# Second cross-attention of a two-layer gated block: scores in pairs with one pair of maxima, rows of maxima made by ScalarE, 24 first scores beside the mixture

### Which function is being tuned?

```python
q = _ln((x @ Wq + bq).reshape(b, s1, H, HD), qn_w, qn_b)        # H = 16, HD = 32
s = jnp.einsum('bhqd,bhkd->bhqk', q, k) * SCALE                  # 512 x 496 main keys
p = jax.nn.softmax(s, axis=-1)
ctx = einsum(p, v);  ctx_dca = the same over the last 16 keys, with their own softmax
out = (ctx + ctx_dca) @ Wo + bo
x = x + tanh(g_xattn[1]) * out
```

### What was edited?

- A unit's two scores always stand together, behind the turned scores. From score 24 on, one `two_maxima` takes the maxima of both banks in two instructions (128x2x496 and 128x2x16) where there were four. A pair of scores now waits for the maxima of the pair before.
- The row of maxima is written by ScalarE, its two halves behind the exponentials of two following units.
- 24 first scores are made beside the mixture (EARLY = 24, before 16): four after each of the first three down products of step 31, with `m_turn(0)` after the third. The transposes of the query tiles 4 to 7 move from behind the down products to between the scores 8 to 11, ahead of them. VectorE's maxima beside the up products are taken one product later.
- V is cleared by VectorE, right after the down products of step 30, no longer by GpSimd behind step 31's last low part.
- Query tile 6 goes to the free XS rows and tile 7 to the other half of SG0, so neither waits for a store. The first exponential function is asked for (a dummy of one column) ahead of the first row of maxima.
- Wo is split in halves on ScalarE and VectorE; the statistics of x are taken one tile at a time; `q_bias` is parted from its means; the side results stand behind the maxima in the units with u % 4 = 1; some side jobs stand at other units.

```diff
@@ beside_gates, beside_downs
-            return [("qs", 8 + f)] if b == 2 else []
+            return [("qs", 8 + f), ("qz", 4 + f)] if b == 2 else []
...
-            [("qz", 4 + q), ("qs", 12 + q)] if b == 2 else [])
+            [("qs", 12 + 4 * q + i) for i in range(4)] if b == 2 and q < 3 else []) + (
+            [("qm", 0)] if b == 2 and q == 2 else [])
@@ halves, empty
         if t in (5, 7):
-            return tuple(SG0[:, i, :].bitcast(f32r) for i in range(2)), {7: 5}.get(t)
-        return (TH[:, :], TL[:, :]), t - 2 if t in (6, 8) else t - 1 if t else None
+            return tuple(SG0[:, t - 5 + i, :].bitcast(f32r) for i in range(2)), None
+        if t == 6:
+            return XS_ROWS, None
+        return (TH[:, :], TL[:, :]), 4 if t == 8 else t - 1 if t else None
@@ first_mixture, product and dve
-            for kind, v in beside_ups(n, f):
+            for kind, v in beside_ups(n, f - 1) if f else ():
...
-                    for v in range(8, 12):
+                    for v in range(6, 12):
                         q_dve[0](e, v)
...
-                    if b == 2:
-                        q_dve[0](e, 12 + q)
+                    for kind, v in beside_downs(n, q):
+                        if kind == "qs":
+                            q_dve[0](e, v)
+                    if b == 2 and q == 0:
+                        q_dve[1](e, 0)
...
+                if b == 1:
+                    q_dve[2](e)
@@ mix
-            vs = list(vs)
+            for v in vs:
+                score(e, v)
             if c == 0:
-                while vs:
-                    score(e, vs.pop(0))
...
             for bank, at, w, start in parts:
-                if vs:
-                    score(e, vs.pop(0))
@@ score
-            if v >= 18:
-                e.wait_ge(s_max, 2 * (v - 1))
+            if v >= EARLY + 2:
+                e.wait_ge(s_max, maxed(v - 2))
@@ pe
-            side_job(e, "m", 0)
-            for v in range(16, 18):
-                score(e, v)
...
-                    for v in [*range(18, 24), *next_scores(u)]:
+                    for v in next_scores(u):
@@ act
+            e.activation(gs[0][:, 1, 0:1], mhalf[:, 0:1], ACT.Exp)
+            row_of_maxima(e, 0, 0)
+            row_of_maxima(e, 0, 1)
...
+                for hf in range(2):
+                    for i in jobs_of(u - 1 - hf, "m"):
+                        if i > LAST_BESIDE_QUERIES:
+                            row_of_maxima(e, i, hf)
+                    for i in jobs_of(u - 2 - hf, "m"):
+                        if i <= LAST_BESIDE_QUERIES:
+                            row_of_maxima(e, i, hf)
+                if u in (1, 3):
+                    e.wait_ge(*ld_wo(16))
+                    at = slice(u - 1, u + 1)
+                    e.activation(Wo[0][:, at, :], WOB[:, at, :], ACT.Copy).then_inc(wo_h, 1)
@@ new on VectorE
+        def two_maxima(e, v):
+            s, i = divmod(v, 16)
+            h, q = divmod(i, 4)
+            e.wait_ge(s_mm, v + 2)
+            for t, (lo, hi) in enumerate(((0, 496), (496, 512))):
+                e.tensor_reduce(MX[s % 2][:, q:q + 2, h, t], PS[:, SBANK:SBANK + 2, lo:hi], axis=X_,
+                                op=ALU.max).then_inc(s_max, 1)
+
+        def whole_values(e):
+
+            e.wait_ge(moe0["g_mm"], 128)
+            for i in range(3):
+                e.memset(V[i][:, 3:5, :], 0.0).then_inc(made_v.sem, 1)
@@ row_of_maxima
-            e.tensor_copy(QS[s % 3][96:112, :, at],
-                          PS[96:112, side["m", s], at].unsqueeze(1).to_broadcast([16, 4, 256])).then_inc(m_row, 1)
+            e.activation(QS[s % 3][96:112, :, at], PS[96:112, m_bank(s), at].unsqueeze(1).to_broadcast([16, 4, 256]),
+                         ACT.Copy).then_inc(m_row, 1)
@@ pool
-            e.wait_ge(moe0["g_mm"], 128)
-            for i in range(3):
-                e.memset(V[i][:, 3:5, :], 0.0).then_inc(made_v.sem, 1)
```

More of the change, by code:

```diff
@@ L822, in flamingo @@
     XW = [XWB[:, 512 * i:512 * i + 512] for i in range(2)]
-    XS = tuple(XSB[:, h, :].rearrange("p (c t) -> p c t", c=4)
-                for h in range(2))
+    XS_ROWS = tuple(XSB[:, h, :] for h in range(2))
+    XS = tuple(x.rearrange("p (c t) -> p c t", c=4) for x in XS_ROWS)
     QW = [STG0[1][:, 512 * i:512 * i + 512] for i in range(4)]
@@ L865, in q_taken @@
             e.wait_ge(s_max, 2 * t + 2)
+        elif kind == "qm":
+            e.wait_ge(m_row, 2)
         else:
@@ L926, in q_high @@
         elif t:
-            e.wait_ge(moe0_u_mul, 128)
+            empty(e, t)
         e.wait_ge(st_y, t + 1)
@@ L932, in flamingo, with qx_stat, qx_means @@
     q_dve = []
[L934 to L937, removed]
+    EARLY = 24
+    def qx_stat(e, k):
+        e.wait_ge(moe0_d_x, 16 * 7 + k + 1)
+        e.bn_stats(st[:, k, :], X[:, k, :]).then_inc(x_st, 1)
+    def qx_means(e, b):
         for k in range(4 * b, 4 * b + 4):
@@ L1090, in first_mixture @@
         ahead = {x: turns[i - 8] for i, x in enumerate(turns) if i >= 8}
-        q_bank.update((x, i) for x, i in bank.items() if x[0] in q_pe or x[0] == "qs")
+        q_bank.update((x, i) for x, i in bank.items() if x[0] in q_pe or x[0] in ("qs", "qm"))
         lasts = {i: x for x, i in bank.items()}
@@ L1730, in side_jobs @@
                 jobs.append(("m", s + 1))
-            if b and 8 * g + k in (3, 7, 8, 9):
-                jobs.append(("o", 4 * (b - 1) + (3, 7, 8, 9).index(8 * g + k)))
+            if b and 8 * g + k in (1, 6, 9, 10):
+                jobs.append(("o", 4 * (b - 1) + (1, 6, 9, 10).index(8 * g + k)))
             if u == NU - 1:
@@ L1814, in sp, with m_bank @@
             four_front["shared"](e)
-        q_pe["qs"] = lambda e, v: score(e, v)
-        q_dve.append(lambda e, v: maximum(e, v))
+        q_pe["qs"], q_pe["qm"] = lambda e, v: score(e, v), lambda e, s: m_turn(e, s)
+        q_dve.extend((lambda e, v: maximum(e, v), lambda e, s: maxima_split(e, s), lambda e: whole_values(e)))
+        def m_bank(s):
+            return side["m", s] if s else q_bank["qm", 0]
         def m_turn(e, s):
@@ L1822, in m_turn @@
             for q in range(4):
-                last = e.matmul(PS[96:112, side["m", s], q * P:(q + 1) * P],
+                last = e.matmul(PS[96:112, m_bank(s), q * P:(q + 1) * P],
                                 MN[:, 8 * q:8 * q + 8, :].rearrange("p a b -> p (a b)"), ident[:, :], start=True,
@@ L2042, in o_add, with side_results @@
                                    ALU.add).then_inc(o_x, 1)
[L2044 to L2049 removed]
+        def side_results(e, u):
+            for t in jobs_of(u - 1, "o"):
+                o_add(e, t)
+            for t in jobs_of(u - 1, "qx"):
+                qx_low(e, t)
+            for t in jobs_of(u - 1, "qq"):
+                q_bias(e, t)
+        def dve(e):
             for u in range(NU + 1):
                 s, k = divmod(u, 8)
[L2052 to L2053 removed]
+                before = u % 4 != 1
                 for t in jobs_of(u - 1, "hl"):
                     h_read(e, t, PS[:, side["hl", t], 0:8])
[L2056 to L2064 removed]
+                if before:
+                    side_results(e, u)
                 if u < NU:
[L2066 to L2067 removed]
+                    for v in next_scores(u)[::2]:
+                        two_maxima(e, v)
                     if k == 3 and s + 1 < NG:
                         maxima_split(e, s + 1)
[L2070 to L2071 removed]
                 if u and u % 4 == 0:
+                    sums_out(e, u // 4 - 1)
                     reciprocals(e, u // 4 - 1)
+                if not before:
+                    side_results(e, u)
+                for t in jobs_of(u - 1, "qq"):
+                    q_means(e, t)
                 for t in jobs_of(u + 1, "qx"):
```

115 lines of the change are left out of this document (59 added, 56 removed).

### What does the profiler show before the change?

How to read it: one execution, slowest core, us unless ns; L and a number is a source line. 1 busy time by engine, 2 the same in 40 slices (tenths; PEclk the granted TensorE clock), 3 DMA queues, 4 the chain that set the end, 5 groups by cost and what they waited for, 6 DMA issues and landing times. The chain is left out here.

```text
span 2150.1 us, 29825 instructions
## 1 busy us (share of the span) xinstructions
PE 2046.8 (95%) x11805; PEld 1596.7 (74%) x11805; DVE 1040.1 (48%) x1866; ACT 711.4 (33%) x1133; POOL 672.1 (31%) x660
## 2 busy tenths in 40 slices
PE   6998999999999999999999998899999999899995
PEld 4775787788888888888888886456555557799994
DVE  6766422212122222212213355776778774777666
ACT  5564512112121121211112222443445454255541
POOL 5454211111111111011111274253543323344526
PEclk9998999999999999999999998899999999999998
DMA  5132101003030120100101016233343320388857
GB/s 194 69 133 98 50 1 45 20 15 123 1 118 20 67 71 0 40 20 20 40 1 45 1 35 148 66 85 84 89 95 75 69 94 20 124 282 282 271 198 235
DMA packets 94330, 184.95 MB, mean 86 GB/s; under 512 B 9632, under 2 KB 34720, under 8 KB 91232
## 3 DMA queue, kind: packets, MB, share of 16 engines
q1 hardware_dynamic: 84640, 126.42, 19.6%
q0 software_dynamic: 9552, 56.63, 8.0%
HBM read 141.47 MB, written 54.13 MB: 91 GB/s over the span
## 5 line engine op out<-in xcount | busy, mean ns | idle before, releaser
L1541 POOL TENSOR_TENSOR ML<-MT,MH 128x512 fp32r<-128x512 f32 x128 | 164.9, 1292 | 790.8 <-ACT MH L1354 790.7
L1492 DVE SCALAR_TENSOR_TENSOR X<-PS,WT,X 128x512 f32<-128x512 f32 x128 | 96.0, 750 | 395.2 <-PE PS L57 394.8
L1354 ACT ACTIVATE MH<-MT 128x512 fp32r<-128x512 f32 x128 | 80.9, 632 | 511.8 <-DVE MT L1423 511.8
L55 PE MATMUL PS<-HH,Wg0h 128*128 128x512 f32 x512 | 201.3, 393 | 0.1
L55 PE MATMUL PS<-Wd0h,MH 128*128 128x512 f32 x512 | 199.7, 390 | 1.4 <-POOL ML L1541 1.4
L56 PE MATMUL PS<-HL,Wg0h 128*128 128x512 f32 x512 | 200.5, 392 | 0.0
L57 PE MATMUL PS<-HH,Wg0l 128*128 128x512 f32 x512 | 200.4, 391 | 0.0
L1423 DVE TENSOR_TENSOR MT<-PS,SG 128x512 f32<-128x512 f32 x128 | 88.4, 691 | 231.3 <-POOL ML L1541 160.1
L55 PE MATMUL PS<-HH,Wu0h 128*128 128x512 f32 x512 | 199.8, 390 | 0.0
L56 PE MATMUL PS<-HL,Wu0h 128*128 128x512 f32 x512 | 199.6, 390 | 0.0
L57 PE MATMUL PS<-HH,Wu0l 128*128 128x512 f32 x512 | 199.6, 390 | 0.0
(11 more groups left out here) (473 smaller groups left out, 4378.6 us busy)
## 6 DMA issues: line engine op xcount, KB each, us to landing
HH<-Kd SPq DMA_DIRECT2D x48, 256.0 KB, 4.2
HL<-Qd SPq DMA_DIRECT2D x48, 256.0 KB, 6.3
Od<-OB SPq DMA_DIRECT2D x46, 256.0 KB, 2.9
STG<-in_Wg SPq DMA_DIRECT2D x8, 1024.0 KB, 5.2
STG<-in_Wu SPq DMA_DIRECT2D x8, 1024.0 KB, 5.3
STG<-in_Wd SPq DMA_DIRECT2D x8, 1024.0 KB, 5.3
X<-in_x SPq DMA_DIRECT2D x16, 256.0 KB, 8.9
Vd<-VO SPq DMA_DIRECT2D x16, 256.0 KB, 2.0
```

Source lines behind the costliest of these rows:

```text
L55: e.matmul(out_, a_[0], b_[0], start=start, stop=False)
L1354: e.activation(M[0][:, f, :], MT[i % 2][:, :], ACT.Copy).then_inc(m_h, 1)
L1492: e.scalar_tensor_tensor(X[:, k, :], PS[:, bank["d", 4 * n + q], :], WT[:, k, x:x + 1], X[:, k, :], ALU.mult, ALU.add).then_inc(d_x, 1)
L1541: e.tensor_tensor(M[1][:, f, :], MT[i % 2][:, :], M[0][:, f, :].bitcast(f32), ALU.subtract).then_inc(m_l, 1)
```

### How long did it take before?

| | us |
|---|---|
| median of 3 runs (2156.4 to 2159.83) | 2158.96 |
| the profiled execution, its own time | 2151.84 |
| its span on the core | 2150.1 |
| TensorE busy in the span | 2046.8 (95%) |
| VectorE, ScalarE, GpSimd busy | 1040.1, 711.4, 672.1 |
| from the first turned scores of the second attention to the end of its unit work | about 1331.75 to 1786.73 |

### What did the forecast say?

TensorE was taken as the bound (busy 397.93 of 407.68 us at full clock from 1379.05 us). Savings of 24.7 + 26.4 + 7 = 58 us off the median of 2158.96 gave 2101 us, range 2087 to 2124.

### Faster or slower?

The kernel now needs 2.7% less time.

| | us |
|---|---|
| the changed kernel, median of 4 runs (2096.39 to 2101.87) | 2100.07 |
| the kernel before, median of 4 runs (2156.4 to 2161.09) | 2159.39 |
| ratio | 0.9725, 95% interval 0.9707 to 0.9742 |
| the profiled execution: own time, span | 2100.42, 2098.7 |

Predicted were 2101 us and 58 us less; measured are 2100 and 59.

A forecast was written before the change was run, and what follows sets the result against it.

The forecast's parts named there:

- The start: Start of the attention, to unit 9: unit 1 soon after unit 0, clock stays up, unit 9 at 1354.3; saves 24.7 us.
- The pairs: Units 9 to 115 on TensorE: 80 units with parted scores lose 0.33 us each; putting them together saves 26.4 us.
- The stalls: TensorE's waits in the steady part: 14.2 us of old ones go, 7 us of new ones come, net 7 us saved.
- The reciprocals and the router's centring: VectorE work in the steady part, expected to make new stalls: 4 us for the reciprocals, 3 us for the centring.
- Rival (c): Better: hardly a new stall in the steady part and first units starting as dense as later; 2091 us, chance 0.09.
- The loop: Steady part, a pair of scores and its maxima: 2.02 us, under the 2.15 us of a free unit.
- The end: Behind the attention: TensorE goes on without a break, the gain is kept, the tail unchanged in length.
- (a): VectorE sets the pace of the steady part: stalls of 20 us and more instead of 7; 2119 us, chance 0.17.
- (b): The start is not mended: group 1's loads or Wo come late, 12 us lost; 2113 us, chance 0.10.
- (d): Steady-part stalls take TensorE's clock down, 8 us for each of 16 groups: about 70 us slower, 2229 us, chance 0.04.

The follow-up runs named there:

- middle_undone: The changed kernel with scores parted, four single maxima to a pair and the rows of maxima written by VectorE, the start kept as changed: 2150.25 us.
- parted_four: The changed kernel with four single maxima a unit and a unit's two scores parted again: 2123.82 us, ratio 0.9823 to the kernel before.

### Why was the prediction right, point by point?

- **The start, 24.7 us.** Unit 0 at 1331.83 was to be about 1330: the whole trace lies 1.45 us later ahead of step 31 already (first up product at 1299.19, in the trace of before 1297.74), so against that product unit 0 is 1.4 us earlier, where some 1.8 was worked out. Unit 0 to 1: 11.3 us saved; unit 1 to 9 takes 23.75 us against 22.6 worked out, so 11.2 instead of 12.3. Together 23.8. The stalls there were near what I put: TensorE waits 0.51 us at unit 1, 0.64 at unit 3 (ScalarE waited 2.76 for Wo) and 1.14 at unit 7, where VectorE had its half of Wo and statistics. The first down product was to come 1.2 us later; 1316.58 against 1313.13 in the earlier trace rows, less the 1.45, is 2.0.
- **The pairs, 26.4 us.** Shown by one edit: 25.5 us for 86 of them, so about 24 for the 80 of the sum.
- **The stalls, 7 us net.** The step that was mis-sized. From unit 9 to the seam 1795.19 - 1379.05 = 416.14 us became 1735.22 - 1356.67 = 378.55: 37.6 us, of which pairs account for 26.4, so stalls give 11.2 (with the measured 0.30 a unit, 13.6). New stalls were put at 7 us (bounds 2 and 20); 0.4 is marked. The old ones were not put too high: taking the writes off VectorE is worth 17.0 us behind unit 9 with parted scores (middle_undone against parted_four), where the list of the prediction had 14.2. The reciprocals and the router's centring, for which I had added 4 and 3 us, find room. Rival (c) was right on this term alone.
- **The loop.** The 992-column maximum: 1187 ns against 1.19 us; the pair of instructions 1.29 from the start of the first to the end of the second against 1.28. ScalarE's row: 1017 ns against 1.03 us, at next to no cost: TensorE's marked waits for ScalarE from unit 9 to the seam are 1.9 us against 1.0 before.
- **The end.** It stayed what it was, 363.5 us against 364.4 in the second execution of the kernel before, but 8.6 more than in the trace that I reckoned from. The sum met the median because I took the saving off the median; taken off the profiled execution it gave 2094. I had no reason for that but the distance of the two; the reason found is the end's own spread. That the median came out within 1 us is in part luck: against the first up product the changed kernel is 61.4 us ahead at the seam, where the sum had 58, with the stalls 4 to 7 us too small and the pairs some 2 too large.
- **The rivals.** (a) falls: VectorE is busy 69%, with 0.4 us of waits for it. But it was near: two memsets more a unit cost 8.8 us, four 64.6. (b) falls here; its mechanism is real, and undoing either edit alone gives a part of it (9.7 and 7.1 us). (d) didn't occur; made on purpose it costs 70.5 / 14 = 5.0 us a group, not 8.

Of the 60 us at the seam, 21.6 are the two edits on the queue and the tiles, given the new middle; 7.6 are what is left when the middle is old and VectorE writes the first rows too. Neither is "the" value of the start: with the old middle unit 9 begins at 1368.21 instead of 1356.67.

### What carries over to other kernels?

Look for room by the loop of the buffer that two engines share, and not by the busy share: a lump of 1.23 us cost 0.81, two thirds of its length, where 0.66 us in every unit cost less than 0.1. When a step waits for a store or a load, follow every instruction behind it on that engine, and ask which PSUM bank each of them gives back. And before a saving is taken off one profiled execution, look whether a stretch that the change doesn't touch varies from execution to execution.

### What did the runs show of the hardware?

- A score between two products of 32-column tiles costs 0.30 us more than beside the other score (25.5 us over 86).
- A maximum over 2 x 496 columns in two PSUM banks takes 1187 ns, against 2 x 665 in single instructions: 0.14 us less.
- The same write of 16x1024 from PSUM with a fourfold source takes 1230 ns on VectorE and 1017 on ScalarE.
- Eleven stalls of 3.3 us and more were followed by TensorE's granted clock at its lower level, at a price of 2.2 to 2.5 us each beside the stall, and so was one of 2.3 us, 5 us behind one of 1.3; fifteen of at most 1.0 us in 387 us weren't.
- The end of the kernel varies by 14 us between executions (354.9 to 369.0) with code that is the same: the same 2222 matmul instructions took TensorE 317.9, 322.8 and 327.7 us in three of them, at a granted clock of 0.94, 0.93 and 0.92.
